# One product for the step rows, B and C of a selective scan, with C turned by transposes

### Which function is being tuned?

```python
x_dbl = xs @ W_x                       # xs: 512 tokens x 512 channels, W_x: 512 x 96
dt_r = x_dbl[..., :64]
Bm = x_dbl[..., 64:80]                 # 16 states
Cm = x_dbl[..., 80:]                   # 16 states
dt = softplus(dt_r @ W_dt + b_dt)
dA = exp(dt * A)                       # for each of the 16 states
dBx = dt * Bm * xs
h = dA_t * h + dBx_t                   # over the 512 tokens
y = sum over n of h * Cm
```

### What was edited?

One product with 96 weight columns (64 step rows, 16 of B, 16 of C) stands at place 14. ScalarE copies its first 64 rows and then, after its own copy is known to be done, the 32 rows of B and C. At place 16 four transposes of 32 x 128 turn the B and C rows into one bank, from which ScalarE copies C's columns at place 17 in place of 21. The product of C at place 21 is gone. The store of B is issued one state earlier (n = 8 for 9). The list of banks has one entry less.

```diff
-        b_rows = m_xc[0:N, 0, TAPS - 1:]
+        bc_rows = m_xc[0:2 * N, 0, TAPS - 1:]
...
-                         ("dtr",), ("comb", 1), ("logits", 1), ("g", 7), ("up", 7), ("comb", 2),
-                         ("bc",), ("comb", 3), ("ranks",), ("g", 8), ("up", 8), ("comb", 4), ("dt", 0), ("comb", 5),
-                         ("g", 9), ("up", 9), ("dt", 1), ("comb", 6), ("comb", 7), ("dt", 2), ("CT",), ("dt", 3)]
+                         ("low",), ("comb", 1), ("logits", 1), ("g", 7), ("up", 7), ("comb", 2),
+                         ("CT",), ("comb", 3), ("ranks",), ("g", 8), ("up", 8), ("comb", 4), ("dt", 0), ("comb", 5),
+                         ("g", 9), ("up", 9), ("dt", 1), ("comb", 6), ("comb", 7), ("dt", 2), ("dt", 3)]
...
             def store_b(seq, r):
-                pt.wait_read(sp, seq + 1, "bc")
+                pt.wait_read(sp, seq + 1, "low")
                 sp.sem_inc(passed, 1)
-                sp.dma_start(b_dram[r, :, :], b_rows).then_inc(b_stored, 16)
+                sp.dma_start(b_dram[r, :, :], bc_rows[0:N, :]).then_inc(b_stored, 16)
...
-                    if b and n == 9:
+                    if b and n == 8:
                         store_b(t - 1, 1 - r)
...
-            def copy_dtr(seq):
-                act.wait_ge(pt.ready, pt.done(seq + 1, "dtr"))
-                nc.scalar.copy(m_dtr, pt.psum("dtr")[0:RK, :]).then_inc(pt.free("dtr"), 1)
-
-            def copy_bc(seq):
-                act.wait_ge(pt.ready, pt.done(seq + 1, "bc"))
-                nc.scalar.copy(b_rows, pt.psum("bc")[0:N, :]).then_inc(pt.free("bc"), 1)
+            def copy_low(seq):
+                act.wait_ge(pt.ready, pt.done(seq + 1, "low"))
+                nc.scalar.copy(m_dtr, pt.psum("low")[0:RK, :]).then_inc(dtr_copied, 1)
+                act.wait_ge(dtr_copied, seq + 1)
+                nc.scalar.copy(bc_rows, pt.psum("low")[RK:RK + 2 * N, :]).then_inc(pt.free("low"), 1)
 
             def copy_CT(seq, r):
                 act.wait_ge(pt.ready, pt.done(seq + 1, "CT"))
-                nc.scalar.copy(m_CT[r][:, :, :], pt.psum("CT")[:, 0:NT * N].rearrange("p (i n) -> p i n", n=N))\
-                    .then_inc(pt.free("CT"), 1)
+                turned = pt.psum("CT")[:, 0:NT * 2 * N].rearrange("p (i n) -> p i n", n=2 * N)
+                nc.scalar.copy(m_CT[r][:, :, :], turned[:, :, N:2 * N]).then_inc(pt.free("CT"), 1)
...
-            def weights_C(t, r):
+            def weights_C(t):
+                pt.wait_read(pe, t, "low")
                 pe.wait_ge(pt.free("CT"), pt.before(t, "CT"))
+                pe.sem_inc(passed, 1)
                 for i in range(NT):
-                    for j in range(NB):
-                        last = nc.tensor.matmul(pt.psum("CT")[:, i * N:(i + 1) * N],
-                                                m_xs[r][:, j, i * P:(i + 1) * P], x_w[:, j, RK + N:RK + 2 * N],
-                                                start=(j == 0), stop=(j == NB - 1))
+                    last = nc.tensor.transpose(pt.psum("CT")[:, i * 2 * N:(i + 1) * 2 * N],
+                                               bc_rows[:, i * P:(i + 1) * P], ident[0:2 * N, 0:2 * N])
                 last.then_inc(pt.ready, 1)
...
                     if at == 14:
-                        run(b, ("dtr",), low_rank, t, 1 - r, "dtr", RK, 0)
+                        run(b, ("low",), low_rank, t, 1 - r, "low", RK + 2 * N, 0)
...
                     if at == 16:
-                        run(b, ("bc",), low_rank, t, 1 - r, "bc", N, RK)
+                        run(b, ("CT",), weights_C, t)
...
-                    if at == 21:
-                        run(b, ("CT",), weights_C, t, 1 - r)
```

More of the change, by code:

```diff
@@ L874, in mixtures_and_scan @@
         dt_done = sem("dt_done")
+        dtr_copied = sem("dtr_copied")
         dA_zero = sem("dA_zero")
@@ L1621, in scan_inputs @@
                     if at == 14:
-                        copy_dtr(t - 1)
-                    if at == 16:
-                        copy_bc(t - 1)
+                        copy_low(t - 1)
+                    if at == 17:
+                        if d:
+                            ph.wait_read(act, t - 3, "h", N - 1, NT - 1)
+                        copy_CT(t - 1, 1 - r)
                     for j in {18: (0,), 19: (1,), 20: (2,), 22: (3,)}.get(at, ()):
@@ L1630, in scan_inputs @@
                         softplus_lin(t - 1, 0, d)
-                    if at == 21:
-                        if d:
-                            ph.wait_read(act, t - 3, "h", N - 1, NT - 1)
-                        copy_CT(t - 1, 1 - r)
                     if at == 22:
@@ L1778, in step_size @@
                 if j == 0:
-                    pt.wait_read(pe, t, "dtr")
+                    pt.wait_read(pe, t, "low")
                 product(t, ("dt", j), pt.psum("dt", j)[:, :], [(dt_w[:, j, :], m_dtr)])
```

### What does the profiler show before the change?

The page is one execution under the profiler, slowest core; times in us unless marked ns, Lnnn a source line. Parts: engine busy times, 40 slices in busy tenths (PEclk is TensorE's granted clock), DMA queues, the critical chain, the costliest instruction groups (busy, mean ns, idle before and its releaser), DMA issues. The chain is left out here.

```text
span 4948.7 us, 67398 instructions
## 1 busy us (share of the span) xinstructions
PE 4056.2 (82%) x21812; PEld 2789.7 (56%) x21812; DVE 3465.2 (70%) x4554; ACT 2544.4 (51%) x3413; POOL 2441.5 (49%) x1345
## 2 busy tenths in 40 slices
PE   3999999778888888888788888888888765559998
PEld 2776666454455555555455555555555443448887
DVE  4444444323999999999999999899999998811111
ACT  1777677413656556546556465465565533222222
POOL 1000000001466575575665765756756657558776
PEclk7999999888898988989888989898889866679999
DMA  2355556741111111111221111112112111048886
GB/s 88 100 158 169 164 168 188 233 131 50 45 62 62 51 57 51 68 52 52 67 60 52 63 60 53 50 52 71 54 53 63 39 30 37 22 149 219 219 222 170
DMA packets 320472, 464.36 MB, mean 94 GB/s; under 512 B 32521, under 2 KB 200714, under 8 KB 309754
## 3 DMA queue, kind: packets, MB, share of 16 engines
q1 hardware_dynamic: 278458, 340.21, 22.8%
q0 software_dynamic: 41664, 119.73, 9.1%
HBM read 364.39 MB, written 106.73 MB: 95 GB/s over the span
## 5 line engine op out<-in xcount | busy, mean ns | idle before, releaser
L1098 POOL TENSOR_TENSOR m_dBx<-dtx,m_B 128x1024 f32<-128x1024 f32 x512 | 1221.2, 2389 | 1075.1 <-DVE m_h L1360 1068.7
L1360 DVE TENSOR_TENSOR_SCAN m_h<-m_dA,m_dBx 128x1024 f32<-128x1024 f32 x512 | 1473.4, 2878 | 79.2 <-POOL m_dBx L1098 78.5
L1571 ACT ACTIVATE m_dA<-m_dt,A 128x511 f32<-128x511 f32 x1024 | 682.4, 714 | 1264.6 <-DVE m_h L1360 1263.3
L1808 PE MATMUL bank<-ident,m_h 128*128 128x128 f32 x4096 | 678.2, 312 | 516.1 <-DVE m_acc L1372 475.7
L1808 PEld LDWEIGHTS bank<-ident,m_h 128*128 128x128 f32 x4096 | 534.0, 160 | 758.9 <-DVE m_acc L1372 307.6
L1372 DVE SCALAR_TENSOR_TENSOR m_acc<-bank,m_CT,m_acc 128x512 f32<-128x512 f32 x960 | 664.0, 732 | 76.1 <-PE bank L1808 75.7
L1702 PE MATMUL bank<-f_xT,gu_w 128*128 128x512 f32 x1280 | 656.6, 662 | 3.4 <-issue 2.5
L1702 PEld LDWEIGHTS bank<-f_xT,gu_w 128*128 128x128 f32 x1280 | 264.6, 218 | 291.3 <-issue 291.3
L1051 POOL MEMSET half<- 128x4 f32 x1 | 0.1, 101 | 838.4 <-issue 838.4
L595 PE MATMUL t_bank<-t_T,t_V 128*16 128x128 f32 (+3 forms) x6144 | 397.7, 279 | 0.0
L2167 DVE TENSOR_TENSOR e_y_sum<-e_bank,e_w 128x512 f32<-128x512 f32 x71 | 49.1, 692 | 451.7 <-PE e_bank L2228 451.7
(11 more groups left out here) (222 smaller groups left out, 6309.7 us busy)
## 6 DMA issues: line engine op xcount, KB each, us to landing
m_B<-b_rows SPq DMA_DIRECT2D x256, 256.0 KB, 3.3
t_T<-pad_coefficients SPq DMA_DIRECT2D x192, 304.0 KB, 3.6
gu_w<-in_gu_w SPq DMA_DIRECT2D x160, 256.0 KB, 3.8
convolved<-t_result SPq DMA_DIRECT2D x96, 256.0 KB, 2.4
t_conv<-convolved SPq DMA_DIRECT2D x96, 256.0 KB, 3.9
gated<-t_gated SPq DMA_DIRECT2D x96, 256.0 KB, 3.6
f_h<-gated SPq DMA_DIRECT2D x16, 1536.0 KB, 8.5
out<-f_x SPq DMA_DIRECT2D x32, 512.0 KB, 4.5
```

The lines of the kernel that those rows point to most:

```text
L1098: nc.gpsimd.tensor_tensor(m_dBx[:, part, :], dtx[:, part, :], m_B[:, n % 2, :].unsqueeze(1).to_broadcast([P, HALF, L]), ALU.mult)\
L1360: nc.vector.tensor_tensor_scan(h, a, b, 0.0, ALU.mult, ALU.add).then_inc(scanned, 1)
L1571: last = nc.scalar.activation(m_dA[:, j, 1:], m_dt[r][:, j, 1:], ACT.Exp, scale=A[:, j, n:n + 1])
L1808: last = nc.tensor.transpose(ph.psum("h", n, i)[:, j * P:(j + 1) * P], m_h[n % 2][:, j, i * P:(i + 1) * P], ident[:, :])
```

### What were the times without the change?

| | |
|---|---|
| time, median of 3 runs | 4948.42 us (4945.64 to 4952.44) |
| the profiled execution's own time, its span | 4951.37 us, 4948.7 us |
| TensorE busy (PE) | 4056.2 us, 82% |
| VectorE busy (DVE) | 3465.2 us, 70% |
| ScalarE busy (ACT) | 2544.4 us, 51% |
| GpSimd busy (POOL) | 2441.5 us, 49% |
| mean granted TensorE clock | 0.88 of full speed |

### Did it help?

The edit hardly moved the run time (-0.35%).

The kernel after takes 4932.71 us (median of 6 runs, 4926.80 to 4937.03) against 4949.93 us before (6 runs, 4945.64 to 4952.44): a ratio of 0.9965 with a 95% interval of 0.9952 to 0.9978. That is 17 us less, inside the predicted range, where 38 us less had been forecast. The profiled execution took 4933.38 us with a span of 4931.4 us, 17.3 us less than the span of before.

The account below looks back on a forecast made before the run. VectorE was taken to set the loop's pace, TensorE mattering only where its in-order queue is behind. 28 us from the loop plus 10 us from the second turn made 38 us, so about 4910 us, range 4888 to 4937.

Parts of the forecast that it names:

- The second turn: Second turn, no scan yet, path through TensorE: down product begins some 10 us earlier without C's passes and with B stored sooner.
- the part of the forecast beyond C's 7.01 us: Second turn: the B store, for which ScalarE's softplus waits, leaves sooner; counted within the some 10 us, without its own size.
- The loop: In 14 turns with a down product and a scan, removing C's product shortens VectorE's 3.66 us wait: 2.0 us each, 28 us.
- The ceiling: In the loop, VectorE soon needs the logarithms, so only about 1.9, say 2.0 us, of the 3.66 us wait can be had.
- The way to end slower: Transposes wait for ScalarE copies, delaying state transposes; VectorE loses 2 us in 14 turns, clock granted less: 4976 us; slower 0.03.

### Why was the prediction half right?

The forecast was 38 us less: 28 us in the loop and 10 us in the second turn of the pipeline. The kernel became 17 us faster, from 4949.93 to 4932.71 us. The main cause is the second turn, which has no scan and in which VectorE waits for TensorE: there the gain is 10.4 us, and another 4.3 us come at the start of the third. The rest of the turns that scan gave nothing, and the remaining 2 us stand ahead of anything that the change touches. That the time fell inside the range is owed to the width of the range and, in part, to 3.1 us that the forecast did not have; the larger of its two terms was absent.

- **The second turn: right.** The forecast said that its path runs through TensorE, that the passes of C fall away, and that B's earlier store lets ScalarE's softplus start sooner. Between the last gate and the first down pass the turn takes 2.05 us in place of 8.99, which is C's 6.94 us; with C's product put back in that turn it is 8.99 again. The kernel then took 4951.62 us, but some 16 us of that are longer idle times of TensorE where the loop jumps back. With 16 more products ahead of the loop, which shift it to a place where these are short again, it took 4943.19 us. Ahead of that, from the step-row product to the last gate, the turn takes 23.75 us in place of 27.20: ScalarE's first softplus operation had waited 4.16 us for the store of B and now waits for TensorE. Together 10.4 us, where 10 had been forecast; the part of the forecast beyond C's 7.01 us was a guess that came out.
- **The loop: wrong, 28 us forecast, none measured (2531.4 and 2531.8 us from the third turn to the 16th).** The step that failed took the wait of 3.66 us, in which VectorE stands for the state transposes behind the first down tile, to be C's doing, because C stood ahead of that tile in TensorE's queue, and took a shorter wait for time won. Between C and the tile stand the state transposes of the next place, and those wait for a bank that VectorE itself frees. C ran while TensorE would have waited: without it TensorE idles 5.33 us there, and VectorE's wait is 3.36 us. Nor were those 0.30 us won: VectorE's next addition runs beside two multiplications of GpSimd and ends 1.09 us behind them before and after, so that it took 2.68 us in place of 2.38, and wait and addition together 6.04 us in both. With C's product back in all turns that scan, the kernel took 4933.94 us, as long as without it, and from the fourth turn on that sum was the same again; only in the third turn, where the multiplications are over by then, did C cost VectorE some 2.5 us.
- **The ceiling: also wrong.** The forecast held that up to 2.0 us of that wait could be had in each turn before the logarithms bind, and left GpSimd out. With the fourth step-size product moved out of the way, so that the wait really fell (46.4 to 14.3 us over twelve turns), the kernel took 4935.54 us, and the stretch from the third turn to the 16th 2535.5 us in place of 2531.8. In the turn read VectorE came 2.84 us earlier and waited 1.03 us for the logarithms, the bound that the forecast had; but its two additions beside GpSimd's multiplications took 5.34 us in place of 3.91, the second 3.26 in place of 1.23, while the multiplications took 5.65 us in place of 4.68. The Trainium skill, in "SBUF — State Buffer", section "SBUF: two separate sides", says that a VectorE operation with two inputs in SBUF and a GpSimd operation that reads SBUF exclude each other on a shared pair of ports, the first holding it to its end. The trace agrees: the multiplications end at 1927.72 us, the addition at 1928.81, 1.09 us later, against its 1.23 us alone.
- **What the forecast did not have: 3.1 us from the list of banks.** This was luck. With 61 entries over six banks, the first product of a turn takes the bank that ScalarE empties last in the turn before, and waits 2.94 us for it at the start of the third turn; with 60 it does not. An entry without work, put back in C's place, brings back this wait and 3.1 of the 4.3 us.
- **The way to end slower** (transposes held up behind ScalarE's copies, 2 us a turn, and a TensorE clock granted less often) did not come: the 64 transposes take 7.0 us in all with no idle time ahead of them, and the granted clock from 1250 to 3750 us was 0.88 of full speed before and after.

### What carries over to other kernels?

An operation that stands ahead of a waiting engine in another engine's queue is the cause of the wait only if nothing between the two waits in its turn: follow the queue from the operation to the wait, and ask of each entry between what releases it. Then ask what would hold the waiting engine next: here VectorE's wait for TensorE was hidden behind GpSimd's multiplications, so that neither a shorter nor a longer one counted. Work taken from an engine that waits for the pacing engine turns into more waiting; it pays in the stages where the order is reversed, here the turn before the scans begin. When a loop is to be compared after a change ahead of it, compare the stretches inside the traces first: a shift of the loop's place alone can be as large as the effect.

### What did the runs show of the hardware?

The jump back of the loop costs TensorE idle time for which the trace shows no wait, about 5 us a jump in the kernel before and after (19.2 and 19.3 us over four jumps). Sixteen small products ahead of the loop raised the four to 32.7 us and the kernel from 4932.71 to 4951.77 us; they cost nothing by themselves, as the second turn's step-row product then started at 1152.79 us, and at 1154.58 without them. A shift twice as far, by another 16 products in the second turn, brought them back to 19.7 us. The Trainium skill, in "Runtime: NRT & Kernel Launch", section "Instruction fetch mechanics", says that instructions are fetched ahead in order and in blocks, and that a jump to a target outside the blocks held stalls until they are fetched. The trace agrees in that the stall stands at the jump and changes with the place of the code; that it is a fetch, and which block boundary makes the difference, is not shown here. Before and after, the idle time at the jumps was equally long, so the measured gain is not of this kind.
